# Paged attention between residual layers: the round trip of values through DRAM in another layout and on another queue

### Which function is being tuned?

```
x = x + einsum('bct,bcd->bdt', x, W0[cond])            # picked 32x32 mix of the tokens
x = x + attention(x, Wq, Wk, Wv, Wo, k_blocks, v_blocks, table, kv_lens)
x = x + einsum('bct,bcd->bdt', x, W2[subj])
x = x + x @ W3.T + s[a] * ((x @ A[a].T) @ B[a].T)       # a low-rank adapter
```

### What was edited?

Values lie in DRAM as [position, block, feature] and no more as [block, position, feature]. For this the 88 blocks of a group are numbered (w, f) and no more (f, w), where f is the batch in the group and w the block of the window, so that for one (position, w) the 8 batches' 128 features are 4 KB in one piece. The load is two transfers of 88 runs of 4 KB, where it was eight transfers of 88 runs of 1 KB. The store still has runs of 512 bytes, and is issued by SP. The order of the keys within `kT`, the key positions and the copies that fill `kT` follow. The list `QUERIES` has tiles 2 and 3 after tiles 24 to 31, `first_pieces(0)` comes at tile 0, and POOL fetches the old blocks of group 2 between the two first fetches of new blocks.

```diff
-    v_d = nc.dram_tensor("values_by_group", [NG, ROWS * BLOCK, KVD], f32, kind="Internal").ap()
+    v_d = nc.dram_tensor("values_by_group", [NG, BLOCK, ROWS, KVD], f32, kind="Internal").ap()
...
-        turned = room[:, 0:2 * BLOCK * ROWS].rearrange("p (i f c o w) -> p i f c o w", i=2, f=GB, c=2, w=W)
+        turned = room[:, 0:2 * BLOCK * ROWS].rearrange("p (i f o w) -> p i f o w", i=2, f=GB, w=W)
...
-        gspread = sb("gspread", [128, 2, GB, W])
+        gspread = sb("gspread", [128, 2, W, GB])
...
-        QUERIES = list(range(8, 24)) + list(range(4)) + list(range(24, NT)) + list(range(4, 8))
+        QUERIES = list(range(8, 24)) + list(range(2)) + list(range(24, NT)) + list(range(2, 8))
...
-                        c, o = int(kind[1]) % 2, 4 * (int(kind[1]) // 2)
-                        v.tensor_copy(kT[n % 2][:, :, c, o:o + 4, :].rearrange("p f o w -> p o f w"),
-                                      ps_m[bank][:, 0:4 * ROWS].rearrange("p (o f w) -> p o f w", o=4, w=W)).then_inc(s_empty[bank], 1)
+                        o = 4 * int(kind[1])
+                        v.tensor_copy(kT[n % 2][:, :, o:o + 4, :].rearrange("p f o w -> p o f w"),
+                                      ps_m[bank][:, 0:4 * ROWS].rearrange("p (o w f) -> p o f w", o=4, w=W)).then_inc(s_empty[bank], 1)
...
-            def store_values(i, g):
-                pool.dma_start(v_d[g, :, :].rearrange("(r o) c -> r o c", o=BLOCK), new[i][0:ROWS, :, 1, :]).then_inc(s_vst[i], 16)
...
-            for i in range(2):
-                pool.wait_ge(s_gnew[i], 16)
-                past_waits()
-                store_values(i, i)
                 if i == 0:
                     fetch_old(0, rd_idx[0:ROWS, 0, 2:3])
...
-                if k % 8 == 5 and k > 0 and k // 8 + 2 < NG:
-                    grp = k // 8 + 2
-                    pool.wait_ge(s_gnew[grp % 2], 16 * (it + grp // 2) + 16)
-                    past_waits()
-                    store_values(grp % 2, 2 * it + grp)
...
+            def store_values(i, g):
+                sp.dma_start(v_d[g, :, :, :].rearrange("o r d -> r o d"), new[i][0:ROWS, :, 1, :]).then_inc(s_vst[i], 16)
+
             def load_values(i, g):
-                by_key = v_d[g, :, :].rearrange("(f w o c) d -> o w f (c d)", f=GB, w=W, c=2)
-                for o in range(HB):
-                    sp.dma_start(vg[i][W * o:W * o + W, :, :, :].rearrange("p f c d -> p f (c d)"), by_key[o]).then_inc(s_vin[i], 16)
+                by_key = v_d[g, :, :, :].rearrange("o (w f) d -> (o w) (f d)", f=GB)
+                for c in range(2):
+                    sp.dma_start(vg[i][:, c, :, :].rearrange("p f d -> p (f d)"), by_key[HK * c:HK * c + HK, :]).then_inc(s_vin[i], 16)
...
+            for i in range(2):
+                sp.wait_ge(s_gnew[i], 16)
+                store_values(i, i)
             sp.wait_ge(s_vst[0], 16)
             load_values(0, 0)
...
+                if k % 8 == 5 and k > 0 and k // 8 + 2 < NG:
+                    grp = k // 8 + 2
+                    sp.wait_ge(s_gnew[grp % 2], 16 * (it + grp // 2) + 16)
+                    past_waits()
+                    store_values(grp % 2, 2 * it + grp)
...
-                if n == 2:
+                if n == 24:
                     root(NT // 2 + 1)
                     a.activation(exp_of_zero[:, :], zcol[:, :], ACT.Exp)
...
-                if n == 3:
+                if n == 0:
                     first_pieces(0)
```

More of the change, by code:

```diff
@@ L79, in cond_resid_kernel @@
         vroom = sb("v_room", [128, GB * 2 * KVD])
-        vg = [half[0:HK, :].rearrange("p (f c d) -> p f c d", f=GB, c=2)
+        vg = [half[0:HK, :].rearrange("p (c f d) -> p c f d", f=GB, c=2)
               for half in (room[:, vg_at:vg_at + GB * 2 * KVD], vroom)]
@@ L734, in look_up_reads @@
                     for f in range(GB):
-                        put(v.tensor_scalar(gspread[:, j, f, :], rd[:, j, :], in_group[:, f:f + 1], None, ALU.mult))
+                        put(v.tensor_scalar(gspread[:, j, :, f], rd[:, j, :], in_group[:, f:f + 1], None, ALU.mult))
                 dve.wait_ge(s_adapt, 16)
@@ L899, in _ @@
                 make(pool.memset(inv[:, i:i + 1], 1.0 / 10000.0 ** (i / HALF)))
-            make(pool.iota(key_i[:, :], pattern=[[1, 2], [2, HB], [BLOCK, W]], base=0, channel_multiplier=0))
+            make(pool.iota(key_i[:, :], pattern=[[1, BLOCK], [BLOCK, W]], base=0, channel_multiplier=0))
             settled()
@@ L1418, in _ @@
                     for j in range(2):
[L1419 removed]
+                        mm(ps[7][0:ROWS, NG * j:NG * j + NG], gspread[:, j, :, :].rearrange("p w f -> p (w f)"), of_group[:, :],
                            start=True, stop=True)
@@ L1448, in misc_step @@
                 if kind[0] == "k":
-                    i, odd, o0 = n % 2, int(kind[1]) % 2, 4 * (int(kind[1]) // 2)
+                    i, o0 = n % 2, 4 * int(kind[1])
                     if kind == "k0":
@@ L1453, in misc_step @@
                     for o in range(4):
-                        last = turn_over(m[:, ROWS * o:ROWS * o + ROWS], new[i][0:ROWS, 2 * (o0 + o) + odd, 0, :], ident[0:ROWS, 0:ROWS])
+                        last = turn_over(m[:, ROWS * o:ROWS * o + ROWS], new[i][0:ROWS, o0 + o, 0, :], ident[0:ROWS, 0:ROWS])
                 if kind == "x2":
@@ L1510, in slot @@
                                       qT[grp % 2][rows, f + f2, :, :].rearrange("p h t -> p (h t)"),
-                                      kT[grp % 2][rows, f + f2, :, :, :].rearrange("p c o w -> p (c o w)"), start=False, stop=True)
+                                      kT[grp % 2][rows, f + f2, :, :].rearrange("p o w -> p (o w)"), start=False, stop=True)
                     last.then_inc(s_qk, 1)
@@ L1516, in slot @@
                     if kb % GB == 0:
-                        pe.wait_ge(s_vin[kb // GB % 2], 16 * HB * (it + kb // 16) + 16 * HB)
+                        pe.wait_ge(s_vin[kb // GB % 2], 32 * (it + kb // 16) + 32)
                     if kb % 4 == 0 and kb >= 4:
@@ L1526, in slot @@
                             for g in range(G):
-                                last = mm(ps_o[HD * g:HD * g + HD, col:col + HPG * C], vg[kb // GB % 2][:, f, c, HD * g:HD * g + HD],
+                                last = mm(ps_o[HD * g:HD * g + HD, col:col + HPG * C], vg[kb // GB % 2][:, c, f, HD * g:HD * g + HD],
                                           pT[:, g, c, HPG * C * f2:HPG * C * f2 + HPG * C], start=(c == 0), stop=(c == 1))
```

### What did one profiled run look like?

How to read it: one execution, slowest core, us unless ns; L and a number is a source line. 1 busy time by engine, 2 the same in 40 slices (tenths; PEclk the granted TensorE clock), 3 DMA queues, 4 the chain that set the end, 5 groups by cost and what they waited for, 6 DMA issues and landing times.

```text
span 483.1 us, 15941 instructions
## 1 busy us (share of the span) xinstructions
PE 399.4 (83%) x5302; PEld 328.0 (68%) x5302; DVE 338.4 (70%) x1156; ACT 317.1 (66%) x1018; POOL 181.4 (38%) x196
## 2 busy tenths in 40 slices
PE   1656699888755489989999999999999999799995
PEld 0545589766533377767878777777777777577774
DVE  7974589954237188878878878888788888558441
ACT  4357577667934268677877786877777768357661
POOL 5300446572046136344353444542643435111000
PEclk9998999999976599999999999999999999979999
DMA  6999867585487977896876978958778689742200
GB/s 198 363 301 357 225 228 218 186 210 192 137 248 174 184 173 148 220 206 171 209 191 156 220 156 212 210 143 227 157 199 209 148 224 169 198 120 58 39 23 24
DMA packets 68827, 89.76 MB, mean 186 GB/s; under 512 B 23755, under 2 KB 61931, under 8 KB 66064
## 3 DMA queue, kind: packets, MB, share of 16 engines
q0 software_dynamic: 13952, 43.78, 34.4%
q1 hardware_dynamic: 46464, 37.51, 31.9%
q10 hardware_dynamic: 8376, 8.03, 4.9%
HBM read 78.94 MB, written 35.13 MB: 236 GB/s over the span
## 4 chain that ended last, share of the span: by engine, by line
PE 43%; ACT 16%; DMA 13%; DVE 13%; issue 8%; SPq 4%; ACTq 1%; POOLq 0%; DVEq 0%
PE bank L1489 8%; ACT p_room L1271 7%; PE score_banks L1509 5%; ACT pT_room L1280 5%; PE bank L1478 4%; PE bank L1459 4%; DVE nmax L796 3%; PE bank L1527 3%; DMA blocks_room<-q_spill 3%; DMA xin<-in_x_dram 3%; PE score_banks L1505 3%; SPq L1075 3%; PE bank L1473 2%; PE bank L1393 2%; DMA blocks_room<-values_by_group 2%
## 5 line engine op out<-in xcount | busy, mean ns | idle before, releaser
L1271 ACT ACTIVATE p_room<-score_banks,nmax 128x176 f32<-128x176 f32 x256 | 101.1, 401 | 76.9 <-DVE nmax L796 70.4
L927 POOL TENSOR_TENSOR rms<-rms,halfpow 128x8 f32<-128x8 f32 x30 | 54.8, 1828 | 120.2 <-DVE rms L602 120.2
L1489 PE MATMUL bank<-ident,p_room 128*88 128x128 f32 x512 | 82.0, 284 | 15.0 <-ACT pT_room L1280 15.0
L1280 ACT ACTIVATE pT_room<-bank 88x512 f32<-88x512 f32 x128 | 75.6, 590 | 16.1 <-PE bank L1489 15.0
L796 DVE TENSOR_REDUCE nmax<-score_banks 128x2 f32<-128x352 f32 x128 | 61.2, 520 | 31.6 <-PE score_banks L1509 31.4
L1489 PEld LDWEIGHTS bank<-ident,p_room 128*88 128x88 f32 x512 | 52.5, 125 | 31.0 <-issue 15.2
L1271 ACT ACTIVATION_READ_ACCUMULATOR p_room<-score_banks,nmax 128x1 f32 x256 | 50.9, 199 | 0.0
L788 DVE COPY blocks_room<-bank 128x352 f32<-128x352 f32 x64 | 32.9, 516 | 21.6 <-PE bank L1454 21.6
L1509 PE MATMUL score_banks<-blocks_room,qT 32*64 32x176 f32 x1024 | 37.1, 348 | 0.0
L1308 ACT ACTIVATE new<-old 88x512 f32<-88x512 f32 x56 | 35.2, 632 | 0.0
L1454 PE MATMUL bank<-ident,new 88*128 88x88 f32 x256 | 31.8, 250 | 3.2 <-DMA new<-written_blocks,rd_idx 1.7
(11 more groups left out here) (251 smaller groups left out, 936.3 us busy)
## 6 DMA issues: line engine op xcount, KB each, us to landing
values_by_group<-new POOLq DMA_DIRECT2D x16, 704.0 KB
blocks_room<-values_by_group SPq DMA_DIRECT2D x64, 88.0 KB
v_room<-values_by_group SPq DMA_DIRECT2D x64, 88.0 KB
xin<-in_x_dram SPq DMA_DIRECT2D x32, 128.0 KB, 2.5
x_spill<-v_room SPq DMA_DIRECT2D x32, 128.0 KB, 2.3
written_blocks<-new ACTq DMA_DIRECT2D x2, 2048.0 KB, 6.8
xin<-x_spill SPq DMA_DIRECT2D x32, 128.0 KB, 7.3
out_dram<-end_room SPq DMA_DIRECT2D x32, 128.0 KB, 4.3
```

Of the source, the lines that this page charges most:

```text
L927: pool.tensor_tensor(out=rms[:, i, 2, :], in0=rms[:, i, 1, :], in1=halfpow[:, :], op=ALU.pow).then_inc(s_rstd, 1)
L1271: last = a.activation(pex[:, k // 2 % 2, g, :], ps_u[half][:, i, 0:KEYS], ACT.Exp, bias=nmax[:, k // 2 % 2, g:g + 1], accum_out=rsum[:, k ...
L1280: a.activation(pT[:, 2 * half:2 * half + 2, :, :].rearrange("p g c r -> p (g c r)"), ps_t[0:HK, :], ACT.Copy).then_inc(s_ptc, 1)
L1489: last = turn_over(ps_t[0:HK, at:at + 128], pex[:, (k // 2 - 1) % 2, 2 * half + i, HK * c:HK * c + HK], ident[:, :])
```

### What were the times without the change?

| | us |
|---|---|
| median of 3 runs | 487.46 (485.27 to 488.79) |
| the profiled execution | 484.86 |
| its span in the trace | 483.1 |

### What was predicted before the run?

The loop was taken as bound by PE and short exchanges, with gains at two transfer stalls: 484.86 - 8.5 (start) - 6.0 (late queries) = 470.4, with 2.6 to the median 473 us; range 466 to 486.

### What happened to the run time?

New time over old: 0.9704, so faster.

The changed kernel takes **473.98 us** (median of 4 runs, 469.47 to 475.35), the kernel before 488.12 beside it (4 runs, 485.27 to 488.99). The ratio is 0.9704, with a 95% interval of 0.9625 to 0.9783. The forecast was 473. The profiled execution took 475.35 us with a span of 473.5, against 484.86 and 483.1. Ratios leave disturbed executions out, so a median and a ratio need not agree to the last digit.

A forecast was written before the change was run, and what follows sets the result against it.

The forecast's parts named there:

- What bounds it: Loop bound by PE and short exchanges; PE stands still for transfers at the start of the slots and late in the loop.
- the late stall: Late in the loop, DVE waits 5.1 us for queries issued behind eight value loads; the stall costs 7.1 us.
- Queries and first pieces: At the start, first fetch moves from 124.69 to about 118.9, second from 133.18 to about 130; query list ends 1.7 earlier.
- Store on SP: Moving the store off POOL gains nothing there; first store from 133.6 takes 9 us, the second 6, landing at 148.
- Load in two transfers: At the start, the load takes 6 us after 148: first product with values at 154 instead of 163.65, wait 2.6.
- What is late next: At the start, group 2's new blocks land at 166, PE wants them at 165: one us lost, 8.5 us gained.
- Late loads of queries: Late in the loop, 16 runs instead of 64 ahead in the queue bring query loads sooner: 6.0 of 7.1 us gained.
- Copies of keys: The 64 DVE copies reading PSUM in steps of 8 elements cost nothing; upper bound 21 us of DVE.
- Only the start gains: Rival, 15%: something else holds the queries late in the loop, so only the start gains; 479 us, range 477 to 482.
- Neither gains: Rival, 12%: two stores delay the first load to 159 to 164, late stall moves to another group; 484 to 490.
- SP's queue choked: Rival, 7%: stores on SP's queue of 12.7 us or more delay query loads in every group; about 511 us.
- The copies of keys: Rival, 6%: DVE's stepped PSUM reads get slow, and all 21 us on the path would make 494 us.

The follow-up runs named there:

- second profile: The changed kernel timed and profiled again with no edit: 473.96 us, ratio 0.9704.
- the kernel with the first group first: Changed kernel with the first group's store ahead of SP's last query spills and its load ahead of the second group's store: 472.1 us, ratio 0.9656.
- before again: The kernel before, unedited, profiled once more in one execution: 496.75 us.
- order alone: Kernel before plus only the new query list, new places of first pieces, and group 2's old blocks between the first fetches: 485.81 us, ratio 0.9905.
- the layout alone: Changed kernel with the store back on GpSimd and the query list and first pieces put back: 481.75 us, ratio 0.9833.
- the numbering alone: Kernel before with only the 88 rows of a group numbered (w, f); DRAM layout, store and loads of 11 rows kept: 510.38 us, ratio 1.0348.
- the layout with 1 KB runs: Changed kernel with store on GpSimd, old query list and first pieces, and loads in eight transfers of 1 KB runs: 479.2 us, ratio 0.9804.

### Why was the prediction right, and where it was not?

*What bounds it.* Right: the loop did not change (214.37 us of PE), and of the 9.5 us between the two profiled executions all but 0.4 lie at the start and in the late stall.

*Queries and first pieces.* Forecast 118.9 for the first fetch and 130 for the second; measured 118.07 and 129.08. Alone this part is worth 0.95%, 4.7 us.

*Store on SP.* Forecast nothing for POOL's issues, and 9 us for the first store from 133.6; measured 7.83 from 134.50, inside the bounds of 4.8 and 14.1. POOL's busy time fell by 21.6 us to 159.8 and its waits for DVE grew from 120.2 to 164.6 us. The estimate of 13.0 us by the rule of the Trainium skill, page "DMA: Bandwidth & Descriptors", section on why a DMA increments its semaphore by 16, does not agree with this trace; the rule itself, 11 engines for 88 rows, no row here can show. With 7.83 us and no wait of DVE for queries in the loop this rival is out.

*Load in two transfers.* Forecast a first product at 154 with a wait of 2.6 us; measured 154.17 with 4.60, and 151.14 with 0.80 in the second profile. The sum held, and so did its wait in the queue: of the load issued at 142.34 the first packet started at 144.01, and 127 of 176 started only after the last packet of the second store had ended at 145.85. In the kernel with the first group first, where no store stands between, the load's packets ended 5.2 us after its issue. The two terms were off by about as much in opposite directions: the second store was done 2 us before the 148 of the forecast, and the load landed 8 us after it and not 6.

*What is late next.* The step **"One us is lost there again"** failed by size. The prediction looked only at the new blocks of group 2. In the first profile the queries of tile 4 were later still, 20.10 us under way, and cost 6.7; in the second the old blocks of group 2 cost 4.79. So of the 8.5 us forecast for the start the first profile kept 2.2 (8.9 gained, 6.7 lost), and the profiled execution took 475.35 and not the 470.4 of the sum.

*Late loads of queries.* The stall did go, but the reason given, fewer runs in the queue, fell: with eight transfers of 1 KB runs it is gone as well, with the other parts of the change and without them. Why it goes is open. And the size of the part was set too low: the layout, which brings the first product no earlier by itself, is worth 1.7 to 2.0%, 8 to 10 us and not 6.0. Some 7 of them are this stall; where the rest lies is not shown, but the execution that the prediction stood on may have been a mild one, since DVE lost 5.8 us to these waits in it, 14.8 in before again and 10.6 in order alone (3.25 of these at the start). The two errors, too much at the start and too little here, nearly cancel: that the median came out 1 us from the forecast is in part luck.

*Copies of keys.* Right: 515 ns for 516, nothing of the bound of 21 us. By the rule of the Trainium skill, page "Advanced Engine Details and Errata", section on PSUM cachelines, each of these reads of 4 bytes would have had a line of 8 bytes to itself. The Trainium skill says it there of matmuls; this copy by DVE shows no price for it.

*The rivals.* Only the start gains: wrong, the layout alone gains without the start. Neither gains: out. SP's queue choked: not by the store, but the place was well seen, since the numbering alone shows what slower work ahead of the loads of queries costs, 17 us by the ratio. The copies of keys: out, as said.

### What carries over to other kernels?

A load that one engine issues in its order behind others has a slack; work it out from the slot in which it is issued and the slot that needs it, and compare it with the issue time of what stands in front, since a change of address pattern alone can use it up. Judge such a stall from two or three profiles of the kernel before: here one place was in all three, and one of them had a second. When several transfers are late at a start, moving one forward can hand most of the gain to the next, as here, where 9.5 us at the first product left 2.2 of the first profile.

### What did the runs show of the hardware that was not expected?

- The issue of one transfer of 88 KB in 88 runs on SP took 296, 697 or 816 ns with the same bytes and runs, and a load of eight of them in the loop 4 to 7, 7 to 10 or 8 to 11 us. The two slow patterns are those in which the addresses in DRAM and the rows of the buffer are stepped through by loops of different lengths; the layout with 1 KB runs, 88 steps on both sides, took 297 ns. That this is the cause was not tried.
- The mean 1 KB packet of this queue took 65 ns with the old loads to 11 rows, 56 to 57 with 1 KB loads to 88 rows, and 57 with the numbering alone, to 11 rows again. The mean 4 KB packet took 302 ns to 11 rows and 246 to 88. The time of the kernels did not follow these.
- A store of 1408 runs of 512 bytes on SP's queue landed in 7.83 us, and one by POOL in 8.91, while SP needed 357 ns to issue it (median of 16) and POOL 1241 (mean of 16).
